# Splitting the query and key products around a transposition, and adding 180 unread products on TensorE, in a ViT block with routed experts

### Which function is being tuned?

```python
h = einsum('bnd,de->bne', patches(x), W)
qkv = layernorm(h) @ W_attn.T + b_attn
att = softmax(where(causal, q @ k.T / sqrt(hd), -inf))
h = h + (att @ v) @ W_o.T + b_o
flat = layernorm(h).reshape(-1, 192)
top_w, top_i = top_k(softmax(flat @ router_w.T), 2)
top_w = top_w / top_w.sum(-1)
for e in range(8):
    w_e = sum(top_w * (top_i == e))
    out += w_e * (gelu(flat @ w1[e] + b1[e]) @ w2[e] + b2[e])
h = h + out
```

### What does the change do?

The products for queries and keys of one tile are four groups of six products; groups 0 and 1 make the queries, 2 and 3 the keys. Groups 0 and 1 now stand ahead of the transposition of the probabilities, 2 and 3 behind it. A new function, `unread`, issues products of 128 x 128 weights with 512 columns into a bank that nothing reads any more. They stand in the last two steps with tiles and the three drain steps, ahead of the rank products (22), ahead of the table products (28, and 6 more ahead of each of its four parts), and ahead of the first gathered rows (24).

```diff
-            def qk(t):
+            def qk(t, js):
                 need(pe, n1_done, t + 1)
                 need(pe, qh_done, t)
                 need(pe, kh_done, 2 * t)
-                for j in range(4):
+                for j in js:
...
-                ins.then_inc(qk_mm, 1)
+                if j == 3:
+                    ins.then_inc(qk_mm, 1)
...
+            def unread(n):
+                for _ in range(n):
+                    nc.tensor.matmul(bank(1, 128, 512), W1[0][:, 0:128], W1[0][:, 0:512], start=True, stop=True)
+
             def step(i):
+                late = i > NT - DRAIN
+                if late:
+                    pe.wait_ge(w_hi, PIECES)
+                    need(pe, vl_done, NT)
                 if has(i):
                     scores(i)
+                if late and not has(i):
+                    unread(4)
                 if has(i - 2):
                     project(i - 2)
                 if has(i - 1):
...
                 for t in norm2_at(i - 1):
+                    if late:
+                        unread(10 if i == NT + DRAIN - 1 else 2)
                     norm2_transpose(i, t)
+                if has(i + 2):
+                    qk(i + 2, (0, 1))
                 if has(i):
+                    if late:
+                        unread(3)
                     transpose_probs(i)
                 if has(i + 2):
-                    qk(i + 2)
+                    qk(i + 2, (2, 3))
                 for t in norm2_at(i - 1):
+                    if late:
+                        unread(2)
                     router(i, t)
...
+            unread(22)
             pe.wait_ge(route, CHOICE)
...
+            unread(28)
             codes_of = [(k, t // CODED) for k in range(TOPK) for t in range(NT)]
...
                 if n in PART_OF:
+                    unread(6)
                     pe.wait_ge(low_placed, PART_OF[n] + 1)
...
             load_experts(0, AHEAD)
+            unread(24)
             transpose_rows(0)
```

### What does the profiler show before the change?

How to read it: one execution, slowest core, us unless ns; L and a number is a source line. 1 busy time by engine, 2 the same in 40 slices (tenths; PEclk the granted TensorE clock), 3 DMA queues, 4 the chain that set the end, 5 groups by cost and what they waited for, 6 DMA issues and landing times.

```text
span 427.0 us, 14485 instructions
## 1 busy us (share of the span) xinstructions
PE 356.2 (83%) x5558; PEld 329.8 (77%) x5558; DVE 256.3 (60%) x662; ACT 212.6 (50%) x431; POOL 171.0 (40%) x214
## 2 busy tenths in 40 slices
PE   4979899989989989897522189999999999999910
PEld 4979889879979989786422179999999999999810
DVE  3787368855856877876459634555555555555426
ACT  5767576775765777663330034444444444444400
POOL 9136221253353362232630244555555555554210
PEclk9999999977977999997555569999999999999985
DMA  8982023442331233236016021323312232222058
GB/s 257 342 252 85 18 56 88 129 122 53 90 112 46 81 111 111 51 108 176 3 47 174 9 48 48 87 58 86 83 54 82 59 86 75 66 50 49 29 192 334
DMA packets 29671, 42.79 MB, mean 100 GB/s; under 512 B 12384, under 2 KB 19408, under 8 KB 29608
## 3 DMA queue, kind: packets, MB, share of 16 engines
q1 hardware_dynamic: 25480, 33.37, 25.9%
q0 software_dynamic: 4128, 8.50, 7.2%
HBM read 30.23 MB, written 9.67 MB: 93 GB/s over the span
## 4 chain that ended last, share of the span: by engine, by line
PE 37%; issue 7%; DVE 6%; POOL 4%; DMA 3%; ACT 1%; SPq 0%; POOLq 0%; DVEq 0%; ACTq 0%
PE PSA L1218 19%; PE PSA L1233 14%; DMA W2h<-yrows 2%; POOL XF L473 2%; PE PSA L1237 2%; PE PSA L1185 2%; DVE PTR L920 1%; POOL REG L480 1%; DVE H L987 1%; DMA REG<-xrows,KBR 1%; POOL REG L479 1%; DVE VB L918 1%; DMA yrows<-KBR 1%; DVE VB L914 1%; PE PSA L1117 0%
## 5 line engine op out<-in xcount | busy, mean ns | idle before, releaser
L1218 PE MATMUL PSA<-YT,W1h 128*128 128x128 f16 x774 | 79.8, 222 | 1.3 <-ACT PTR L665 0.7
L1218 PE MATMUL PSA<-YT,W1l 128*128 128x128 f16 (+1 forms) x516 | 76.9, 222 | 0.0
L1233 PE MATMUL PSA<-W2h,PTR 128*128 x516 | 70.9, 246 | 0.3 <-DVE PTR L679 0.3
L1218 PEld LDWEIGHTS PSA<-YT,W1h 128*128 x774 | 64.8, 99 | 5.4 <-DVE YT L949 1.7
L510 POOL DMA_INDIRECT yrows<-KBR x43 | 43.0, 999 | 64.1 <-DVE KBR L964 64.1
L665 ACT ACTIVATE PTR<-PSA 128x768 f32<-128x768 f32 x43 | 34.8, 810 | 64.8 <-PE PSA L1218 64.8
L1233 PE MATMUL PSA<-W2l,PTR 128*128 x258 | 63.5, 246 | 0.0
L505 POOL DMA_INDIRECT REG<-xrows,KBR x43 | 41.8, 972 | 43.3 <-DVE KBR L941 25.6
L670 ACT ACTIVATE PTR<-PTR 128x768 f16<-128x768 f32 x43 | 36.3, 844 | 44.3 <-PE PSA L1237 44.3
L679 DVE SCALAR_TENSOR_TENSOR PTR<-PTR 128x768 f16<-128x768 f32 x43 | 41.2, 958 | 27.0 <-ACT PTR L670 27.0
L1218 PEld LDWEIGHTS PSA<-YT,W1l 128*128 (+1 forms) x516 | 50.6, 98 | 0.0
(11 more groups left out here) (162 smaller groups left out, 781.6 us busy)
## 6 DMA issues: line engine op xcount, KB each, us to landing
WSTG<-w SPq DMA_DIRECT2D x16, 384.0 KB, 3.4
WSTG<-w SPq DMA_DIRECT2D x16, 336.0 KB, 3.4
REG<-xt SPq DMA_DIRECT2D x12, 324.0 KB, 5.4
W1l<-xt SPq DMA_DIRECT2D x10, 324.0 KB, 7.2
VB<-VP SPq DMA_DIRECT2D x99, 19.1 KB
H<-hrows SPq DMA_DIRECT2D x6, 288.0 KB, 2.8
xrows<-REG SPq DMA_DIRECT2D x1, 1600.5 KB
hrows<-H SPq DMA_DIRECT2D x1, 1296.0 KB
```

The costliest lines, as they stand in the source:

```text
L1218: ins = nc.tensor.matmul(bank(2 * u + f // (FC // 2), 128, FC // 2 * ST_)[:, w:w + ST_], weights[a, c], YT[0:rows, at:at + ST_], start=k = ...
L1233: nc.tensor.matmul(bank(4 + u, ST_, C), GP[a][:, at:at + ST_], weights[b], start=(f, a, b) == (0, 0, 0), stop=False)
```

### How long did it take before?

| what | us |
|---|---|
| median of 3 runs | 428.76 (424.58 to 429.3) |
| the profiled execution's own time | 429.13 |
| its span | 427.0 |
| PE busy | 356.2 |
| DVE busy | 256.3 |
| ACT busy | 212.6 |
| POOL busy | 171.0 |

### What was expected?

TensorE and its clock set the pace in the attention loop; from 200 to 250 us the path runs through DVE, table products and gathered rows. 428.8 - 2 - 7 - 1.4 - 2 + 1 = about 417 us; predicted 416, range 407 to 425.

### Did it help?

Faster: a run takes 3.2% less time than it did.

The changed kernel takes 412.80 us (median of 4 runs, 412.60 to 413.36); the kernel before took 426.67 us beside it (4 runs, 424.22 to 429.30). The ratio is 0.968, with a 95% interval of 0.960 to 0.975. The profiled execution has a span of 410.5 us. The trace holds 164 unread products, 66 in the steps and 98 in the placing, and not the 180 of the title.

A forecast was written before the change was run, and what follows sets the result against it.

The forecast's parts named there:

- both terms of the loop: Attention loop: 2 us saved directly by twelve query products in the wait, and 7 us from slow-clock stretches prevented.
- the loop's two slow stretches: Attention loop: some ten us each at about half clock, 4.4 us each; one or two prevented, 4.4 to 8.8 us.
- The filled wait itself: Attention loop: twelve query products stand in the probabilities' transposition's wait for ACT; 2 us saved over the loop directly.
- Drain and placing: Behind the loop, clock at half from 200 to 250 us: 1.4 us and 2 us to win, 1 us charged.
- 1 us of overrun: Ahead of table and gathered rows: unread products last about as long as the waits; 1 us charged.
- The first term: First thirty upward products, behind the gathered rows: 3.38 us at half clock against 1.99 us, so 1.4 us to win.
- The other terms: Drain and placing: 2 us from short TensorE steps on the path (transposes, router, rank, table products), less 1 us charged.
- The price of the fill: Unread products: at most 0.27 us each at full clock, 0.45 at half; 34 ahead of the table up to 9 us.
- The forecast's way to be slower: Drain and placing: half-clock fill runs 14 us beyond the waits, loop's slow stretches stay: about 436 us; slower 0.10.

### Why was the prediction right, and which of its terms were off?

**The direction and the size.** I forecast 416 us within 407 to 425, against 428.8 us (the terms added up to 417 us); it became 412.80 us against 426.67 us, 13.9 us less. The main cause is the split of the query and key products, two of whose four groups now fill TensorE's wait for the exponentials in each step of the attention loop: with the split alone the kernel took 414.50 us (413.20 to 416.21), against a median of 429.82 us without it on the same chip, whose 13 runs begin at 420.26 us. By the length of its steps the loop is 14.1 us shorter, where the prediction had 9 us: the direction and the mechanism were right, both terms of the loop too small. The forecast came close all the same, because the kernel before took 426.67 us and not 428.8 us, while the 14.1 us are read from an execution of 429.13 us. The unread products give the last 1.7 us (414.50 to 412.80 us). That is less than the spread of the split's four runs, but two traces account for it, as told below.

**The clock in the loop.** The prediction held that the loop's two slow stretches follow from short idle times on TensorE and cost 4.4 us each, and that one or two would go; it put 7 us on this. Both are gone in the trace, and they had cost 4.8 us each by the length of the steps, 9.6 us in all. The changed kernel's four runs all have a mean clock of 0.979 or 0.980, so none of the four is likely to have had one. The link was argued from one thin stretch, which is weak evidence; two runs bear it out. With twelve query products made in the wait, thrown away and made again, the clock stayed at full through the loop too. With the wait left open and the 164 unread products elsewhere, the traced run had two slow stretches, the first in another place than before. The Trainium skill ("TensorE: Matmul & The Clock Gate", section "A second HAM failure mode: psum-queue depth-cycling") describes such a swing between half and full clock for an engine that idles briefly between groups of products. The trace agrees: with the wait left open, the waits just ahead of a fall were 0.8 and 0.5 us.

This also fits the spread of the kernel before. Its 13 runs on one chip took 420.26 us at a mean clock of 0.913 to 441.70 us at 0.867. The split alone has 0.913 in its profiled run without any slow stretch in the loop, so the fastest runs of before had probably none either; those have no trace. By that reading the clock was worth about 9.6 us of the median there (429.82 - 420.26) and the filled wait 5.8 us (420.26 - 414.50). The unread products without the split say much the same: their four runs took 428.66 us at a mean clock of 0.954, 423.47 and 423.11 us at 0.969, and 418.42 us at 0.980, the clock of the changed kernel. That is some 5 us for each slow stretch, and 5.6 us (418.42 - 412.80) for the filled wait where no slow stretch is left.

**The filled wait itself: undersized.** The prediction set 2 us for the twelve products that move into the wait, from the waits late in the loop. Over the whole loop TensorE's wait for the exponentials was 5.7 us in ten waits and fell to 1.2 us. By the length of the steps it brought 4.5 us, the idle time that went. TensorE's work sets the length of a step once the wait is full: with the wait filled by products that are thrown away and made again, twelve more in each step, the usual step was 6.75 us instead of 6.18 us, as much longer as twelve such products take (0.57 us).

**Drain and placing: slightly oversized.** The prediction took 1.4 us from the first upward products, 2 us from other short products, and charged 1 us of overrun: 2.4 us in all, against the 1.7 us measured. The first term held: the first thirty upward products took 1.88 us, and 3.39 us with the unread products left out (the split alone). The other terms show in the chains of these two kernels. The last tiles' norm starts 1.28 us sooner with the unread products (196.78 against 198.06 us). From there to the last table group it takes 28.06 us instead of 26.91 us, so 1.15 us are given back. The ten unread products between the last two transpositions of the second norm stand on the path with 2.16 us. In sum 1.5 + 1.28 - 1.15 is 1.6 us. The short rank and table products on the path, from which the prediction hoped to win, won nothing: from the choice of experts to the last table products it took 21.2 us before and after.

**The price of the fill.** The prediction's bound was 0.27 us per unread product at full clock, and it feared that 34 ahead of the table would outlast their wait. Ten took 2.16 us on the path, 0.216 us each, so 34 take 7.3 us, and that path stayed at 21.2 us all the same. The Trainium skill ("TensorE: Matmul & The Clock Gate", section "Wait — 56ns, not 53.3ns?") gives 215.7 ns from one product of 512 columns to the next at full clock; the trace agrees with 0.216 us.

**The forecast's way to be slower** was a fill that runs at half clock and outlasts its waits, with the slow stretches still in the loop: about 436 us. Its terms give that figure only if the 3.4 us that a full clock was to win behind the loop are still counted; without them 428.8 - 2 + 14 is 441 us. It didn't come about, since the clock stayed at full from the loop to the upward products (1.00 in every stretch from 187 to 237 us). With the unread products of the last steps and the drain left out it did in part: the 22 ahead of the rank products began at half clock and took 7.51 us instead of 4.9 us, and the kernel took 414.51 us.

### What carries over to other kernels?

Where TensorE bounds a loop and waits for another engine for half a microsecond in many of its steps, move independent products of the same step ahead of the wait. It saves the wait (4.5 us here), and it can save twice as much by keeping the clock up (9.6 us here); look at the granted clock behind each thin stretch, and at the spread of the runs, before you price a short wait. Products that nobody reads were worth much less (1.7 us): they paid as far as short products at half clock lay on the path, and cost where they stood on the path themselves, as the ten between two transpositions did (2.16 us).

### What was not expected of the hardware?

A slow stretch is long compared with what precedes it: with the unread products alone, waits of 0.8 and 0.5 us stood ahead of 12 us at half clock, in which TensorE was busy all the time (4.00 of 4 us in three stretches running). Nor does every thin stretch bring one. In the same execution, some 25 us earlier, waits of 0.8, 0.6 and 0.2 us left TensorE busy for 2.59 of 4 us, and the clock stayed at full:

```profile
92.00:96.00 4.00, 2.59 (x44) 2.23 (x41) 2.60 (x8) 3.36 (x7) 3.19 (x6) 1.00 0.38 102
94.00:98.00 4.00, 3.58 (x69) 3.31 (x71) 3.06 (x6) 2.77 (x9) 1.20 (x2) 1.00 0.28 71
```

In the kernel before, waits of the same lengths (0.8, 0.6 and 0.2 us, at 86 to 91 us) stood ahead of its first slow stretch. Which of the thin stretches brings a fall changed between executions, and these runs don't tell what decides it.
